# Fused attention block on eight cores: packed inputs, weights through five smaller stages, another order of calls

## The diff under test

Small inputs are packed with larger ones: the constants, norm weights, rotary table, positions and mask form one block with the half of the gate weights that meets `x` (`gxf`), which is loaded second; `norm0` goes with the token inputs, `ln_mlp` with the late weights. The weights go in 15 chunks instead of 10, through five stages of 1024 columns instead of three of 1536; each of the 6 units of the MLP's gate and up products has a chunk of its own and waits for that chunk alone. VectorE does the low parts of the four qkv chunks (and two of the high parts), ScalarE takes the four diagonal matrices over from GpSimd, and VectorE takes `cv_blocks` from ScalarE. The order of the calls changes on every engine, with the two token tiles out of step. The idle products after the first 12 become 40 single ones, most of them behind a wait of their own.

```diff
-STAGE = 2 * QKV
-RING = 3
+STAGE = 8 * P
+RING = 5
...
-        chunks = [(a["w_qkv"][k], P, E * QKV, ...) for k in range(KD)]
+        chunks = [(a["w_qkv"][k, e], P, QKV, qkv_hi[:, k, e], qkv_lo[:, k, e]) for k in range(KD) for e in range(E)]
...
+        for n in range(UNITS):
+            cols = slice(n * KD * E * 2 * P, min((n + 1) * KD * E * 2 * P, KD * E * GU))
+            chunks.append((a["w_gu"][:, cols], P, cols.stop - cols.start, gu_hi[:, cols], gu_lo[:, cols]))
...
+        def turn(n):
+            return n // RING + 1
...
 sync (loads)
             sp.dma_start(xw[:, :], a["xw"]).then_inc(xw_in, 16)
+            sp.dma_start(gxf[:, :], a["gxf"]).then_inc(gxf_in, 16)
             sp.dma_start(cx[:, :], a["cx"]).then_inc(cx_in, 16)
-            sp.dma_start(fixed[:, :], a["fixed"]).then_inc(fixed_in, 16)
-            sp.dma_start(pos_i[:, :], a["pos"].partition_broadcast(S)).then_inc(pos_in, 16)
-            sp.dma_start(w_l0[:, 0:2 * KD * D + D], a["w_l0"]).then_inc(l0_in, 16)
-            sp.dma_start(mask_in[:, :, :], a["mask"]).then_inc(mask_dma, 16)
-            sp.dma_start(ln[:, :, :], a["ln"]).then_inc(ln_in, 16)
-            sp.dma_start(trig_tab[:, :], a["trig_tab"]).then_inc(trig_in, 16)
             sp.dma_start(b_row[:, :], a["b_gate"]).then_inc(b_in, 16)
+            sp.dma_start(w_l0[:, 0:KD * D + D], a["w_gate_m"]).then_inc(gate_m_in, 16)
+            load_chunk(1)
             load_chunk(0)
-            load_chunk(1)
-            sp.dma_start(x_tok[:, :, :], a["x_tok"]).then_inc(xtok_in, 16)
-            sp.dma_start(norm0[:, :], a["norm0"].partition_broadcast(P)).then_inc(norm0_in, 16)
+            sp.dma_start(xn[:, :], a["xn"]).then_inc(xn_in, 16)
+            load_chunk(3)
+            load_chunk(2)
+            load_chunk(4)
...
 vector
             softmax0()
             split_hi(0)
             split_lo(0)
+            split_lo(1)
             fuse(0)
+            fuse(1)
+            split_hi(3)
+            split_lo(3)
             weigh(0)
-            split_lo(1)
-            fuse(1)
+            split_lo(2)
             split_ft(0)
...
 tensor
+            def warm_scores(t):
+                pe.wait_ge(qt_r, t + 1)
+                idle_product(G(t))
...
             keep_warm(12, H(0))
-            pe.wait_ge(xw_in, 16)
-            ... (q0)
-            keep_warm(2, H(0))
+            warm_start()   # 3 times
+            q0_product()
+            warm_start()   # 2 times
+            gate_x(1, 0)
+            warm_start()
+            gate_x(0, 0)
             scores0()
-            keep_warm(2, H(0))
-            pe.wait_ge(pos_done, 5)
-            pe.wait_ge(trig_in, 16)
-            mm(ps[:, TRIG_CV, 0:2 * HD], onehot[:, :, :], trig_tab[:, :]).then_inc(trig_mm, 1)
-            pe.wait_ge(l0_in, 16)
-            ... (gm)
+            gate_x(0, 1)
+            gate_x(1, 1)
+            trig_product()
+            gm_product()
+            warm_start()
+            probs0_t()
             gate_bias(0)
-            gate_x(0)
             attend0()
-            context_gate(0)
-            gate_x(1)
+            gate_bias(1)
+            context_gate(0)
             context_gate(1)
             fused_t(0)
-            ctx_kv()
-            qkv_high(0, 0)
             fused_t(1)
+            qkv_high(0, 0)
+            qkv_high(1, 0)
             qkv_high(0, 1)
+            qkv_low(0)
             qkv_values(0)
...
             def gate_up(n):
+                pe.wait_ge(w_lo_r[(GU_CHUNK + n) % RING], turn(GU_CHUNK + n))
                 if n == 0:
-                    for r in range(RING):
-                        pe.wait_ge(w_lo_r[r], (GU_CHUNKS - r + RING - 1) // RING)
                     pe.wait_ge(mit_hi_r, NT)
```

More of the change, by code:

```diff
@@ L37 @@
 QKV = 3 * D
-STAGE = 2 * QKV
-RING = 3
-HALF = FULL * 2 * D // 2
+STAGE = 8 * P
+RING = 5
 EPS_COL = D
+AT_LN = P + S + 8
+AT_TRIG = AT_LN + 3 * KD
+AT_POS = AT_TRIG + 2 * HD
+AT_MASK = AT_POS + S
+FIXED = AT_MASK + 2 * NT
 def build_program(nc, a, out):
@@ L149, in inner, with gu_part @@
             return slice(0, P if n < FULL else LEFT)
-        chunks = [(a["w_qkv"][k], P, E * QKV, qkv_hi[:, k].rearrange("p e n -> p (e n)"),
-                   qkv_lo[:, k].rearrange("p e n -> p (e n)")) for k in range(KD)]
+        def gu_part(w, n, k=0, e=0, u=0):
+            width = 2 * P if n < FULL else UP_LEFT + LEFT
+            at = n * KD * E * 2 * P + (k * E + e) * width + u * P
+            return w[:, at:at + min(P, width)]
+        chunks = [(a["w_qkv"][k, e], P, QKV, qkv_hi[:, k, e], qkv_lo[:, k, e]) for k in range(KD) for e in range(E)]
@@ L154, in build_program @@
+        DENSE_CHUNK = len(chunks)
         chunks += [(a["w_dense"], P, KD * E * D, dense_hi[:, :, :].rearrange("p k n -> p (k n)"),
                     dense_lo[:, :, :].rearrange("p k n -> p (k n)"))]
[L156 to L161 removed]
@@ L162, in build_program @@
[L162 to L171, removed]
@@ L172, in build_program @@
-        xtok_in, raw_in = sem("xtok_in"), sems("raw_in", RING)
+        GU_CHUNK = len(chunks)
+        for n in range(UNITS):
+            cols = slice(n * KD * E * 2 * P, min((n + 1) * KD * E * 2 * P, KD * E * GU))
+            chunks.append((a["w_gu"][:, cols], P, cols.stop - cols.start, gu_hi[:, cols], gu_lo[:, cols]))
+        DOWN_CHUNK = len(chunks)
+        dh, dl = (w[:, 0:FULL].rearrange("p n c -> p (n c)") for w in (down_hi, down_lo))
+        for n in range(0, FULL, 2):
+            cols = slice(n * E * D, min(n + 2, FULL) * E * D)
+            chunks.append((a["w_down"][:, cols], P, cols.stop - cols.start, dh[:, cols], dl[:, cols]))
@@ L173, in build_program, with down_chunk @@
+        chunks.append((a["w_down_left"], LEFT, E * D, down_hi[0:LEFT, FULL], down_lo[0:LEFT, FULL]))
+        def turn(n):
+            return n // RING + 1
+        def down_chunk(n):
+            return DOWN_CHUNK + (n // 2 if n < FULL else (FULL + 1) // 2)
+        xw_in, cx_in, gxf_in, gate_m_in, b_in, xn_in, late_in = (
+            sem(n) for n in "xw_in cx_in gxf_in gate_m_in b_in xn_in late_in".split())
         stored = sem("stored")
-        w_hi_r, w_lo_r, w_lo_v = sems("w_hi_r", len(chunks)), sems("w_lo_r", RING), sem("w_lo_v")
+        raw_in, w_hi_r, w_lo_r = (sems(n, RING) for n in "raw_in w_hi_r w_lo_r".split())
@@ L250, in split_chunk @@
                 _, rows, cols, hi, _ = chunks[n]
-                act.wait_ge(raw_in[n % RING], 16 * (n // RING + 1))
-                copy(hi, stage[0:rows, n % RING, 0:cols]).then_inc(w_hi_r[n], 1)
+                act.wait_ge(raw_in[n % RING], 16 * turn(n))
+                copy(hi, stage[0:rows, n % RING, 0:cols]).then_inc(w_hi_r[n % RING], 1)
             def squares(n, t):
@@ L265, in ck_blocks, with q0_out, exp0, gm_out @@
             def ck_blocks():
+                act.wait_ge(ck_mm, 1)
                 for m in range(4):
-                    last = copy(ckblk[:, m, :], ps[:, GM_CK, 0:TOK], consts[:, 2 + m:3 + m])
+                    last = copy(ckblk[:, m, :], ps[:, CK, 0:TOK], consts[:, 2 + m:3 + m])
                 last.then_inc(ck_r, 1)
[L270 to L276, removed]
+            def q0_out():
+                act.wait_ge(q0_mm, 1)
+                copy(q0[:, :], ps[:, Q0, 0:TOK], float(D) ** -0.5).then_inc(q0_r, 1)
+            def exp0():
+                act.wait_ge(low0_r, 1)
+                act.activation(p0[:, 0, :], p0[:, 0, :], ACT.Exp).then_inc(exp0_r, 1)
+            def gm_out():
+                act.wait_ge(gm_mm, 1)
+                copy(w_ctx[:, D:2 * D], ps[:, GM, 0:D]).then_inc(gm_r, 1)
+            def p0_t_out():
+                act.wait_ge(p0t_mm, 1)
+                copy(p0[:, 1, :], ps[:, P0T, 0:P]).then_inc(p0t_r, 1)
+            def am_out(t):
+                act.wait_ge(am_mm, t + 1)
+                copy(am[:, tile(t)], ps[:, H(t), 0:P]).then_inc(am_r, 1)
+            def trig_out():
+                act.wait_ge(trig_mm, 1)
+                copy(trig[:, :, :], ps[:, TRIG, 0:2 * HD]).then_inc(trig_r, 1)
+            def mask_tables():
+                act.wait_ge(gxf_in, 16)
+                copy(ident_r[:, :], ident)
+                copy(causal_r[:, :], causal).then_inc(mask_set, 1)
+            def diagonals(t):
+                act.wait_ge(picks, 1)
+                for e in range(E):
+                    last = copy(diag[:, t, e, :], ident, pick[:, e, t:t + 1])
+                last.then_inc(diag_r, 1)
             def gate(t):
@@ L396, in _ @@
[L396 to L402, removed]
+            q0_out()
+            exp0()
+            diagonals(0)
+            p0_t_out()
+            gm_out()
+            diagonals(1)
@@ L403, in _ @@
+            am_out(0)
+            split_chunk(1)
+            am_out(1)
             gate(0)
-            act.wait_ge(scale_r, 1)
-            split_chunk(1)
+            gate(1)
+            mask_tables()
+            trig_out()
             squares_f(0)
-            gate(1)
-            squares_g(0)
+            split_chunk(2)
```

(270 more changed lines are left out.)

244 lines of the change are left out of this document (106 added, 138 removed).

## What the kernel has to compute

```
# layer 0
mp     = ctx @ W_mem.T
attn   = softmax(x @ mp.T / 16)                    # within a sequence
mctx   = attn @ mp
gate   = sigmoid([x, mctx] @ W_gate.T + b_gate)
x      = rmsnorm(x + gate * mctx, norm_w)
# layer 1; vm picks one of two experts (v, l) for each token
qkv    = where(vm, rms(x) @ v_qkv, rms(x) @ l_qkv)
q, k   = rotary(q), rotary(k)                      # 16 heads of 16
x     += where(vm, c @ v_dense, c @ l_dense)       # c = causal attention
x     += cross_attention(rms(x) @ cq_w, ctx @ ckv_w) @ cdense_w
mi     = rms(x)
x     += where(vm, silu(mi @ v_gate) * (mi @ v_up) @ v_down,
                   silu(mi @ l_gate) * (mi @ l_up) @ l_down)   # inner width 688
```

## Baseline

| what | value |
|---|---|
| time, median of 3 runs | 102.97 us (102.41 to 103.15) |
| profiled execution: its own time | 103.64 us |
| its span on the slowest core | 101.9 us |
| TensorE busy | 88.0 us, 668 products |
| VectorE / ScalarE / GpSimd busy | 44.6 / 45.5 / 40.2 us |
| mean granted TensorE clock of that core | 0.915 of full speed |
| weight and input DMA | 8.98 MB, 3250 packets |
| first input, 384 KB: issue to landing | 3.7 us |
| rotary table, 8 KB: issue to landing | 7.9 us |

### Profiler output for the unedited kernel

The page is one execution under the profiler, slowest core; times in us unless marked ns, Lnnn a source line. Parts: engine busy times, 40 slices in busy tenths (PEclk is TensorE's granted clock), DMA queues, the critical chain, the costliest instruction groups (busy, mean ns, idle before and its releaser), DMA issues.

```text
span 101.9 us, 1712 instructions; the slowest of 8 cores (98.5 to 101.9 us)
## 1 busy us (share of the span) xinstructions
PE 88.0 (86%) x668; PEld 70.5 (69%) x668; DVE 44.6 (44%) x111; ACT 45.5 (45%) x106; POOL 40.2 (39%) x40
## 2 busy tenths in 40 slices
PE   5890199989999997999775899899899999999990
PEld 5660165546789974788553657788699999985870
DVE  1004376007551949995264079424913332260311
ACT  5030030118599949997748537935601222241000
POOL 6000148002874735899697966002100221152000
PEclk9998555555799999999999999999999999999999
DMA  1849999560061080065771000000000000000101
GB/s 22 282 78 279 321 319 350 142 238 0 0 208 79 11 245 31 0 199 154 211 211 65 0 6 0 0 0 6 0 0 0 0 0 6 0 0 0 52 0 52
DMA packets 3257, 9.08 MB, mean 89 GB/s; under 512 B 769, under 2 KB 1410, under 8 KB 3250
## 3 DMA queue, kind: packets, MB, share of 16 engines
q1 hardware_dynamic: 3250, 8.98, 29.0%
HBM read 8.72 MB, written 0.26 MB: 88 GB/s over the span
## 4 chain that ended last, share of the span: by engine, by line
PE 55%; DMA 13%; ACT 10%; POOL 9%; SPq 3%; issue 3%; DVE 3%; POOLq 1%; DVEq 0%; ACTq 0%
PE ps L790 53%; DMA trig_tab<-in_trig_tab 8%; POOL gu_lo L724 6%; DMA stage<-in_w_down 5%; ACT gu_hi L246 2%; ACT down_hi L246 2%; POOL down_lo L724 1%; ACT vblk L246 1%; PE ps L938 1%; ACT res L246 1%; POOLq L45 1%; ACT sm L328 1%; POOL h_lo L745 1%; DVE sm L590 1%; DVE top L588 1%
## 5 line engine op out<-in xcount | busy, mean ns | idle before, releaser
L724 POOL TENSOR_TENSOR gu_lo<-stage,gu_hi 128x1392 fp32r<-128x1392 f32 x4 | 12.7, 3178 | 4.0 <-ACT gu_hi L246 4.0
L790 PE MATMUL ps<-idle 128*128 128x256 f32 x63 | 12.7, 333 | 1.2 <-DVE idle L660 1.2
L745 POOL TENSOR_TENSOR h_lo<-hb,h_hi 128x256 fp32r<-128x256 f32 (+1 forms) x6 | 4.4, 736 | 16.9 <-ACT h_hi L246 16.9
L790 PEld LDWEIGHTS ps<-idle 128*128 128x128 f32 x63 | 10.0, 218 | 1.6 <-DVE idle L660 1.2
L790 PE MATMUL ps<-t_hi,gu_hi 128*128 128x256 f32 (+1 forms) x44 | 10.7, 281 | 0.0
L790 PE MATMUL ps<-t_hi,gu_lo 128*128 128x256 f32 (+1 forms) x44 | 10.6, 281 | 0.0
L790 PEld LDWEIGHTS ps<-t_hi,gu_hi 128*128 128x128 f32 (+1 forms) x44 | 8.3, 188 | 0.0
L790 PEld LDWEIGHTS ps<-t_hi,gu_lo 128*128 128x128 f32 (+1 forms) x44 | 8.2, 187 | 0.0
L724 POOL TENSOR_TENSOR down_lo<-stage,down_hi 128x1280 fp32r<-128x1280 f32 (+1 forms) x3 | 7.1, 2365 | 2.3 <-ACT down_hi L246 2.3
L724 POOL TENSOR_TENSOR qkv_lo<-stage,qkv_hi 128x384 fp32r<-128x384 f32 x2 | 4.3, 2166 | 8.7 <-ACT qkv_hi L246 6.9
L643 DVE SCALAR_TENSOR_TENSOR hb<-hb,ps 128x256 f32<-128x256 f32 (+1 forms) x6 | 2.5, 420 | 11.9 <-ACT hb L379 11.9
(11 more groups left out here) (164 smaller groups left out, 195.9 us busy)
## 6 DMA issues: line engine op xcount, KB each, us to landing
stage<-in_w_gu SPq DMA_DIRECT2D x4, 696.0 KB, 5.0
stage<-in_w_qkv SPq DMA_DIRECT2D x2, 768.0 KB, 9.8
stage<-in_w_down SPq DMA_DIRECT2D x2, 640.0 KB, 5.3
w_l<-in_w_l SPq DMA_DIRECT2D x1, 640.0 KB, 8.9
stage<-in_w_dense SPq DMA_DIRECT2D x1, 512.0 KB, 10.6
xw<-in_xw SPq DMA_DIRECT2D x1, 384.0 KB, 3.7
w_late<-in_w_late SPq DMA_DIRECT2D x1, 384.0 KB, 10.4
cx<-in_cx SPq DMA_DIRECT2D x1, 256.0 KB, 4.2
```

Source lines behind the costliest of these rows:

```text
L724: pool.tensor_tensor(lo[:, cols], stage[0:rows, n % RING, cols], f32(hi[:, cols]), ALU.subtract).then_inc(w_lo_r[n % RING], 1)
L745: pool.tensor_tensor(h_lo[r, n, :], hb[r, n % HB, :], f32(h_hi[r, n, :]), ALU.subtract).then_inc(h_lo_r, 1)
L790: return pe.matmul(o, lhs, rhs, start=start, stop=stop, skip_group_check=True)
```

## Forecast, written ahead of the run

The prediction blamed waits and slow products at the start and at 43 to 55 us. Its terms, 6.5 + 2 + 4.5 + 1.5 = 14.5 us, took 103.0 to 88.5 us, range 84 to 95.

## Measured

Run time went down by 10.9%.

The changed kernel takes 0.891 of the time of before (95% interval 0.883 to 0.898): 103.1 us become about 91.7 us, 11.3 us less. That ratio is of the two of five executions in which no core of the changed kernel lost TensorE's clock for long; the three others, in which two or three cores did, ended at 93.9 to 95.8 us, and the median is 94.72 us, 8.3 us less than before.

A forecast was written before the change was run, and what follows sets the result against it.

The forecast's parts named there:

- the start: Start of the kernel: the transpose at about 11.5 us instead of 18.0, 6.5 us, plus 2 us from steadier products.
- 2 us of clock in the products behind it: Products after the softmax's transpose, about a third at low clock: steadier products may return 2 to 4 us, counted 2.
- the 14.77 us behind the gate products: Products following the softmax's transpose at the start, said to be about a third at the low clock.
- the 5.76 us before them: Gate products at the start, said to run 5.76 us more before the first softmax can be transposed.
- the table's transfer of 7.91 us: At the start, the 8 KB rotary table queued behind larger transfers, said to hold TensorE from 4.21 to 12.12 us.
- The middle: Stretch at 43 to 55 us and the cross attention behind it: 4.5 us from smaller stages, perhaps 1.5 from GpSimd.
- a wait of ScalarE for a down chunk of 5.49 us: At 43 to 55 us, ScalarE stands 5.49 us; five smaller stages start that transfer much earlier, counted 4.5 us.
- 1.5 us from GpSimd: Cross attention: gets perhaps 1.5 us from a free GpSimd.
- ScalarE's copies and splits: Possible loss: pressed into a shorter stretch, they could take back some 4 us.
- Its strongest way to a slower time: Fewer idle products lose the clock in attentions and MLP; with two new in-order waits near 105 us; slower 0.04.
- The MLP: From 72.30 us, with 17.28 us of unbroken products: keeps its products and gives nothing.

## Review

### Why the prediction was right in direction and size, and wrong in two terms

**The main cause is the start, by more than forecast.** The forecast took 8.5 us from the start: 6.5 us because the small inputs no longer hold up the gate products and the softmax's transpose, and 2 us of clock in the products behind it. Measured on the median core, the softmax is transposed 6.7 us earlier (10.9 against 17.6 us), the products behind it take 3.1 us less (6.7 against 9.8 us), and so the first qkv product, with which layer 1 begins, comes 9.8 us earlier (17.6 against 27.4 us). Everything behind it follows: in the kernel before, the stretch from that product to the MLP was 45.7 to 45.8 us on every core, however early or late it began.

**The clock was mis-sized: it cost about 6 us and not 2.** With only idle products added to fill TensorE's wait for the rotary table, loads and order as before, the products from the rotary product to the first qkv product took 9.4 us instead of 15.4 on the median core; four gate products took 1.13 us instead of 2.07. Of the 6.0 us, 3.4 lie behind the transpose, where the forecast counted 2, and 2.6 in the gate products ahead of it, which it had counted with the wait. The first qkv product came 5.4 us earlier, and this is rather too little, since the idle products ran on beyond the table's landing. With only the inputs packed it came 3.9 us earlier, and seven of eight cores still ran all or most of their gate products at half clock. With both it came 7.3 us earlier, and the kernel took 97.0 us, 0.951 of before. So of these 7.3 us the clock makes 3.4 to 5.4 and the packing 1.9 to 3.9, by which comes first, and the two make 7.3 of the 9.8 us. The rest fits what else changed at the start, gate products under the softmax and the late weights' products moved back, but neither was tried alone. In the changed kernel the work itself keeps the clock at the start: without the 40 single idle products seven of eight cores read a granted clock of 1.00 from 10 to 20 us, and the first qkv product came at 18.3 us on the median core. I had read the clock's cost off the 14.77 us behind the gate products and left out that the 5.76 us before them ran at half clock too. I had also read the table's transfer of 7.91 us as time in which it held TensorE; TensorE stood 4.54 us of it, and the half clock behind cost more than the wait:

```profile
12.25 0.60 PE L790 MATMUL ps<-trig_tab,onehot 64*128 64x32 f32 x2 [4.54 <-DMA trig_tab<-in_trig_tab]
```

The section "HAM oscillation" of the page "TensorE: Matmul & The Clock Gate" of the Trainium skill says the same as a mechanism: a wait for a transfer in which the array stands idle makes the products after it run cold. The trace agrees: 4.54 us idle on the slowest core, then a granted clock of 0.50 from 10 to 20 us.

**The middle was mis-sized, and for a wrong reason.** The forecast took 4.5 us from a wait of ScalarE for a down chunk of 5.49 us and 1.5 us from GpSimd. With a fourth stage alone the kernel took 102.98 us, 1.006 of before, and the stretch from the qkv products to the MLP stayed at 45.7 us. The row of 5.49 us was a transfer's length in the chain; ScalarE had stood 0.44 us for it. The stretch did shrink in the changed kernel, to 42.3 to 44.0 us on undisturbed cores. On core 0 that is the first attention: up to the product of the cross attention's queries it takes 24.3 us instead of 27.9, and from there to the MLP 18.5 instead of 17.8. It comes from the rest of the change as a whole (order of calls, smaller chunks, work moved between engines); which part does it wasn't tried. That product before and after, on core 0:

```profile
55.89 0.71 PE L790 MATMUL ps<-x_t,w_late 128*128 128x128 f32 x4 [1.05 <-ACT x_t L246]
```

```profile
41.67 0.71 PE L866 MATMUL ps<-x_t,w_late 128*128 128x128 f32 x4
```

**The change brought a wait of its own.** The forecast gave ScalarE's copies and splits up to 4 us as a possible loss. One such loss was found: a split for the MLP stood ahead of the first tile's queries and waited for its chunk until 25.8 to 27.8 us. With that split moved behind them, the scores started by 27.6 us on all cores instead of 29.2, and undisturbed cores needed 42.7 to 42.8 us for the middle instead of 42.3 to 44.0.

**What the forecast feared happened in part.** Its strongest way to a slower time was a clock lost in the attentions, because there are fewer idle products. In the profiled execution two of eight cores lost it at 30 to 31 us and needed 45.5 and 46.4 us for the middle, about as much as before; the other six needed 42.3 to 44.0. Without the 40 single products seven of eight lost it and the time was 97.8 to 102.9 us, so the singles do the work of the 51 that they replace, nearly. Why one core falls and another with the same gaps doesn't stays open; removing the longest gap did not settle it.

**The MLP gave nothing, as forecast:** 28.0 us to the end before and after.

In sum: an undisturbed core gained about 9.8 us at the start and 2.9 us in the middle (45.7 to 42.8 us on core 0), against 8.5 and 6.0 forecast. The time is that of the slowest core and fell by 11.3 us where no core lost the clock for long, by 8.3 us in the median, against 14.5. That the total came so near is in part luck: the start gave more than forecast, the middle less, and its 2.9 us came by another way than the wait that they were counted for.

### What to carry to other kernels

A transfer in the chain of waits is as long as its flight; before it is counted as a gain, look at the idle time of the engine that took it, here 0.44 us against 5.49, and 4.54 against 7.91. An idle stretch of TensorE can cost twice, once itself and once in the products behind it at half clock (here about 4.5 and 6 us), and the second part can be priced alone by filling the wait with idle products. The filling must end when the transfer lands: 45 idle products held the next product up to 4.5 us beyond that. Where a later stretch has the same length on all cores, whatever their start, each microsecond won ahead of it arrives at the end.

### What the runs showed of the hardware

The granted clock in the records can be wrong. With the inputs packed, core 2's window reads 1.00:

```profile
10.00:20.00 10.00, 9.55 (x25) 5.33 (x25) 3.04 (x5) 1.81 (x6) 2.17 (x1) 1.00 1.00 254
```

but its four gate products took 2.08 us in that window and the same four 1.13 us on core 1, so core 2 ran at half clock. The duration of a known product was the safer gauge here. The section "Seeing it yourself" of the page "TensorE: Matmul & The Clock Gate" of the Trainium skill warns that these clock events were seen to be unreliable; this trace agrees.

Eight cores with the same program don't get their inputs at the same time. In the kernel before, the rotary product started as soon as its table had landed, at 9.26 us on core 3 and at 12.25 us on core 1; core 3 ended first (98.5 us) and core 1 last (101.9 us), and the time is that of the last. On core 3 the wait was 1.90 us, and four gate products behind it still took 2.08 us, as at half clock:

```profile
9.26 0.38 PE L790 MATMUL ps<-trig_tab,onehot 64*128 64x32 f32 x2 [1.90 <-DMA trig_tab<-in_trig_tab]
...
12.53 2.08 PE L790 MATMUL ps<-w_l,xw 128*128 128x256 f32 x4
```
